# Where the low halves of x squared are made: GpSimd in SBUF, or VectorE from an accumulator's PSUM banks

**Profiler page.** The page is one execution under the profiler, slowest core; times in us unless marked ns, Lnnn a source line. Parts: engine busy times, 40 slices in busy tenths (PEclk is TensorE's granted clock), DMA queues, the critical chain, the costliest instruction groups (busy, mean ns, idle before and its releaser), DMA issues.

```text
span 287.4 us, 3915 instructions
## 1 busy us (share of the span) xinstructions
PE 265.1 (92%) x1182; PEld 214.3 (75%) x1182; DVE 206.6 (72%) x197; ACT 212.2 (74%) x224; POOL 224.7 (78%) x122
## 2 busy tenths in 40 slices
PE   1999999899979999899979997999979997999996
PEld 1996877688867887688857885788858885788885
DVE  0068598488676888688676868688667867698882
ACT  0524679577986799588977799579977799578771
POOL 5110887987889887997799797997799797997880
PEclk9999999799999999999999999999999999999999
DMA  7979874886458871886458672886368654850000
GB/s 142 197 168 209 199 164 96 201 186 146 94 117 197 178 164 37 198 187 153 111 117 201 146 164 65 202 197 148 82 145 201 145 129 100 198 123 0 2 0 0
DMA packets 31848, 39.58 MB, mean 138 GB/s; under 512 B 23248, under 2 KB 23392, under 8 KB 31712
## 3 DMA queue, kind: packets, MB, share of 16 engines
q1 hardware_dynamic: 29168, 38.42, 59.9%
q10 hardware_dynamic: 2448, 1.05, 1.9%
q0 software_dynamic: 224, 0.01, 0.1%
HBM read 5.91 MB, written 0.00 MB: 21 GB/s over the span
## 4 chain that ended last, share of the span: by engine, by line
POOL 36%; PE 22%; issue 22%; DVE 9%; ACT 7%; DMA 2%; DVEq 1%; POOLq 0%; ACTq 0%
POOL z_lo L268 23%; POOL z_hi L264 6%; POOL parts L251 6%; DVE z L398 6%; PE acc L600 5%; PE acc L596 4%; PE acc L597 4%; ACT sums L317 3%; PE acc L543 3%; PE acc L534 3%; ACT z_hi L323 2%; PE sums L525 2%; DMA x_all<-W 2%; DVE x_sum L388 1%; POOL parts L256 1%
## 5 line engine op out<-in xcount | busy, mean ns | idle before, releaser
L268 POOL TENSOR_TENSOR z_lo<-z,z_hi 128x1024 fp32r<-128x1024 f32 x64 | 153.6, 2408 | 33.7 <-ACT z_hi L323 31.2
L316 ACT ACTIVATE z_hi<-sums 128x1024 fp32r<-128x1024 f32 x64 | 65.7, 1027 | 51.7 <-DVE z L398 51.7
L403 DVE TENSOR_TENSOR z_lo<-sums,z_hi 128x1024 fp32r<-128x1024 f32 x64 | 78.1, 1221 | 35.8 <-ACT sums L317 34.8
L596 PE MATMUL acc<-z_hi,w_hi 128*128 128x512 f32 x256 | 102.2, 399 | 0.3 <-DVE w_lo L472 0.3
L597 PE MATMUL acc<-z_hi,w_lo 128*128 128x512 f32 x256 | 101.8, 398 | 0.0
L398 DVE TENSOR_TENSOR z<-sums,x_rep 128x1024 f32<-128x1024 f32 x64 | 78.0, 1218 | 21.8 <-PE sums L525 21.6
L600 PE MATMUL acc<-z_lo,w_hi 128*128 128x512 f32 x256 | 82.3, 403 | 11.9 <-POOL z_lo L268 11.9
L600 PEld LDWEIGHTS acc<-z_lo,w_hi 128*128 128x128 f32 x256 | 47.9, 191 | 27.2 <-POOL z_lo L268 17.3
L317 ACT ACTIVATE sums<-sums 128x1024 f32<-128x1024 f32 x64 | 65.5, 1024 | 0.0
L596 PEld LDWEIGHTS acc<-z_hi,w_hi 128*128 128x128 f32 x256 | 48.8, 191 | 11.6 <-DVE w_lo L472 0.6
L597 PEld LDWEIGHTS acc<-z_hi,w_lo 128*128 128x128 f32 x256 | 49.0, 191 | 11.1
(11 more groups left out here) (71 smaller groups left out, 111.9 us busy)
## 6 DMA issues: line engine op xcount, KB each, us to landing
x_rep<-x_all SPq DMA_DIRECT2D x128, 128.0 KB, 2.3
stack<-parts SPq DMA_DIRECT2D x128, 128.0 KB, 2.3
x_all<-x SPq DMA_DIRECT2D x8, 512.0 KB, 4.0
x_all<-W SPq DMA_DIRECT2D x1, 512.0 KB, 5.5
x_all<-W ACTq DMA_DIRECT2D x1, 512.0 KB, 9.3
x_all<-W ACTq DMA_DIRECT2D x1, 256.0 KB, 10.7
turns<-turns_in ACTq DMA_DIRECT2D x1, 256.0 KB, 10.4
rolls_f<-rolls_in SPq DMA_DIRECT2D x1, 128.0 KB, 10.5
```

The lines of the kernel that those rows point to most:

```text
L268: nc.gpsimd.tensor_tensor(z_lo[:, s, t, :], z[:, s, t - AC, :], z_hi[:, s, t, :].bitcast(F32), ALU.subtract).then_inc(LO[t], 1)
L316: nc.scalar.activation(z_hi[:, s, t, :], bank, ACT.Square).then_inc(rounded, 1)
L403: nc.vector.tensor_tensor(z_lo[:, s, t, :], flat(sums[:, t, :, :]), z_hi[:, s, t, :].bitcast(F32), ALU.subtract).then_inc(LO[t], 1)
L596: nc.tensor.matmul(out(h), w_hi[:, t, :], cut, start=start, stop=False)
```

**Old kernel.**

| | before |
|---|---|
| time, median of 3 runs | 288.26 us (288.02 to 289.39) |
| profiled execution: its time / its span | 289.24 us / 287.4 us |
| PE (TensorE) busy | 265.1 us (92%) |
| DVE (VectorE) busy | 206.6 us (72%) |
| ACT (ScalarE) busy | 212.2 us (74%) |
| POOL (GpSimd) busy | 224.7 us (78%) |
| DVE subtraction 128x1024 from PSUM (L403), mean | 1.221 us |
| POOL subtraction of the squares (L256), mean, 7 of them | 2.415 us |

**Task.**

```python
def cin_layer(W, b, xk, x0):
    return einsum('ohm,bhd,bmd->bod', W, xk, x0) + b[None, :, None]
h1 = cin_layer(W1, b1, x0, x0)        # x0: 512 x 32 x 64
h2 = cin_layer(W2, b2, h1, x0)        # all layers have 64 units
h3 = cin_layer(W3, b3, h2, x0)
y = concatenate([h1, h2, h3], axis=1).sum(axis=2) @ W_out + b_out
```

**Change tried.** The square of x for the next granule is written whole into the two accumulator banks that ScalarE has just read, behind a wait for that read; VectorE subtracts the rounded square from it and writes the low half to `parts`. TensorE waits for this subtraction before it starts the third chunk of the granule, which uses those banks. GpSimd's subtraction goes. For the first granule, in the setup, nothing changes.

```diff
@@ GpSimd
-            def sq_low(G):
-                pool.wait_ge(sq_done, G + 1)
-                nc.gpsimd.tensor_tensor(parts[:, 3, :].bitcast(F32R), parts[:, 3, :], parts[:, 2, :],
-                                        ALU.subtract).then_inc(sq_lo_done, 1)
...
-                    if g == 1 and not last:
-                        sq_low(G + 1)
                     low_of(n, s, AC)
@@ ScalarE
             def square_full(G):
-                nc.scalar.activation(parts[:, 3, :], x_cols(G), ACT.Square).then_inc(sq_done, 1)
+
+                act.wait_ge(uv_ready, QUADS * (G - 1) + 1)
+                act.nop(nofuse=True)
+                nc.scalar.activation(flat(acc[:, 0:HALVES, :]), x_cols(G), ACT.Square).then_inc(sq_done, 1)
...
-            square_full(0)
+            nc.scalar.activation(parts[:, 3, :], x_cols(0), ACT.Square).then_inc(sq_done, 1)
@@ VectorE
+            def sq_low(G):
+                dve.wait_ge(sq_done, G + 1)
+                nc.vector.tensor_tensor(parts[:, 3, :].bitcast(F32R), flat(acc[:, 0:HALVES, :]), parts[:, 2, :],
+                                        ALU.subtract).then_inc(sq_lo_done, 1)
...
                         sum_uv(c - 1, ns, G if g else G - 1, (g + 3) % 4)
+                    if g == 1 and not last:
+                        sq_low(G + 1)
                     if g == 3 and not last:
                         sum_x(G + 1)
@@ TensorE
                     if not (first and g < 2):
                         pe.wait_ge(uv_ready, c - 1)
+                    if g == 2 and not last:
+
+                        pe.wait_ge(sq_lo_done, G + 2)
```

**Forecast.** TensorE was taken to set the pace. Each of seven granules swaps a 1.89 us stop for 2.06 us, 1.2 us more in all, plus a few tenths for VectorE's later product: 289.6 us expected, range 288.0 to 292.3.

**Effect.** Slower: a run takes 1.5% more time than it did.

| | before | after |
|---|---|---|
| time, median (range) | 288.50 us (288.02 to 289.39), 4 runs | 292.85 us (292.04 to 293.47), 4 runs |
| ratio, 95% interval | | 1.0146 [1.0109, 1.0182] |
| span of the profiled execution | 287.4 us | 290.9 us |
| mean granted clock of TensorE in it | 0.994 | 0.971 |
| PE / DVE / ACT / POOL busy | 265.1 / 206.6 / 212.2 / 224.7 us | 266.1 / 212.9 / 213.5 / 208.8 us |

The forecast was 289.6 us, with a range of 288.0 to 292.3; the kernel became slower by 1.5%, more than the range allowed.

The account below looks back on a forecast made before the run.

Parts of the forecast that it names:

- The old stop goes: TensorE's wait for GpSimd's low half, 1.89 us late in the granule shown, should disappear in all seven granules preparing a next one.
- A new stop of 2.06 us against the old 1.89: At each granule's third chunk TensorE waits for VectorE's subtraction, starting about 145.05, 2.06 us late; the old GpSimd stop cost 1.89.
- So 0.17 us more per granule, 1.2 us in all: New stop less old stop at TensorE, 2.06 - 1.89 = 0.17 us more per granule; 1.2 us over seven granules.
- A few tenths for VectorE's later product: VectorE's product moves back some 1.1 us, ScalarE's square after it; TensorE should not feel it, but a few tenths were added.
- The strongest way to the other side: Whole square and sum of uv come earlier, VectorE's subtraction ends near 144.0: stop 1.0 us, seven granules gain 6 us, 282 us.

**Why the prediction was wrong.**

The main cause of the measured 1.5% is TensorE's clock, which the forecast did not have in its sum. The new stop of TensorE, where it waits for VectorE's subtraction in the accumulator's banks, is about as long as the old one, where it waited for GpSimd; but behind it the clock falls from 2.4 to 1.2 GHz more often. In each of two profiled runs of the changed kernel the clock fell behind three of seven stops, in the profiled run before behind one of seven. A fall makes the granule of the changed kernel 1.61 us longer (33.21 instead of 31.60 us). With spare matmuls in the stops of both kernels, so that the clock did not fall behind them, the changed kernel took 287.61 and the old one 289.25 us: without these falls the change is about 0.6% faster, not slower.

Point by point:

- **The old stop goes.** Right: no wait of TensorE for GpSimd is left in the profile after.
- **A new stop of 2.06 us against the old 1.89.** Right, by the way that was forecast: the subtraction follows the sum of uv, and TensorE's third chunk started at 145.80 instead of 143.74 us. That the last digit fits is luck: other stops were 1.94 us. The idle time of all seven stops rose from 11.9 to 13.3 us, 0.7 us of it at the first stop.
- **So 0.17 us more per granule, 1.2 us in all.** This is the step that failed, and twice. First, the price of a stop was taken to be its length, and the clock behind it was put at nothing. Two runs show that small differences in length cost more than that. With a GpSimd copy of 0.29 us added ahead of the low half that TensorE waits for in the old kernel, and nothing of the change, the stops grew by 0.26 us, 1.8 us in all, but the time rose by 3.8 us to 293.59 us (ratio 1.0157 [1.0129, 1.0186]), at a mean granted clock of 0.977 against 0.992. With one useless matmul of 0.23 us put into the new stop, whose end stayed where it was, the changed kernel took 289.19 us (ratio 0.9973 [0.9953, 0.9993]) at 0.990. So a difference of 0.2 us in the idle part of a stop, about 1.6 against about 1.8 us, was worth 1.2 to 1.7% in that last case (the changed kernel itself had ratios of 1.009 and 1.0146 in two other sets of runs), or 3.4 to 5.0 us, where the forecast gave the whole change 1.2. Second, the sum left out a second, short wait for GpSimd in each granule, which the change also removed: in the granule looked at, TensorE was 0.16 us late by it, and 0.1 us more for the restart. It shows as idle time in the row of the weight loads alone. With it the change is a gain of 0.1 us per granule before the clock, and 0.14 to 0.18 us by the distances of the stops.
- **A few tenths for VectorE's later product.** Not seen: with the subtraction ahead of the sum of uv, and the product later still, the kernel took 285.94 us. Where TensorE does not stop (squares in SBUF, subtraction on VectorE: 279.09 us) the longer queue of VectorE shows, with 4.3 us of waits in all, but for the low half of DD behind the product: with the product back in its old place, ahead of the subtraction, 3.4 us were left, and the time was 278.48 us. In the changed kernel the stop covers it.
- **The strongest way to the other side**, the subtraction ending a microsecond earlier, did not come about: it ended 2 us after the time at which TensorE was ready, as forecast. But a part of it is to be had: putting the subtraction ahead of the sum of uv saves 0.3 us of each stop, and with the clock that takes the changed kernel from 1.009 to 1.015 of the old one to 0.984 [0.978, 0.989].

What the change was a way around was not GpSimd's load but the order of its work: with the subtraction left on GpSimd, behind the low half that TensorE waits for and not ahead of it, the kernel took 276.56 us (ratio 0.9512 [0.9465, 0.9559]).

What stays open is why the clock falls behind one stop and not behind the next of the same length. In the changed kernel's two profiled runs it fell behind the third, fifth and seventh stop, of 1.81, 1.77 and 1.77 us idle in one and 1.81, 1.89 and 1.90 us in the other; it did not behind the stops between, of 1.89 and 1.89, and 1.81 and 1.77 us, nor behind the first, of 2.53 us in both, nor the second, of 1.66 and 1.74 us. So the runs show that longer stops bring more falls, but within one run the length does not tell which stop brings one.

Open is also why the setup, the same in both kernels, had a fall in some executions: in both profiled runs of the changed kernel and, of the twelve others, in one, that of the old kernel with its stop filled. So it does not need the change, but whether the change makes it more frequent was not tested. An estimate for the 3.5 us between the first two profiled spans: three falls of 1.61 us after, less the one before of about 1.2 us (32.91 against 31.74 us), 1.0 us more in the setup, and 0.14 us less in each of seven granules make 3.6 us. How the 4.35 us between the medians divide was not measured run by run, since only one run of each set has a trace.

**What to carry to other kernels.**

Price a stop of TensorE not only by its length: look at the granted clock behind it, and compare the distance between like events with and without a fall. Where a stop cannot be removed, a few spare matmuls in it, which write what is there already or add zero, can keep the clock up: here they took the changed kernel from 1.009 to 1.015 of the old one to 0.991 to 0.993, with the stop ending when it did. Shortening the stop by 0.3 us, which kept the clock up too, gained more (0.984). And before work is moved from an engine that comes too late, look at whether the order of that engine's work is the reason; here one subtraction moved down by a line gained 4.9%, and the move to another engine and memory lost 1.5%.

**What the runs showed of the hardware.**

- Longer stops were followed by more falls of the clock, but of stops of nearly the same length one was followed by a fall and another not. In the profiled runs, none of the seven stops of 1.32 to 1.76 us idle with the subtraction put first was followed by one, and none of the seven of 1.37 to 1.82 us with one spare matmul; of the stops of the changed kernel three of seven (1.66 to 1.89 us, the first 2.53), and three of seven again in its second profile; with stops of 2.20 to 2.68 us six of seven. The fall comes only when the matmuls run again: behind the stop that ends at 112.59 they start 0.23 us apart up to 113.40, and 0.41 to 0.43 us apart from there to 116.80.
- The Trainium skill ("TensorE: Matmul & The Clock Gate", section "HAM oscillation — how this bites in real kernels") says that a kernel whose matmuls wait between groups can pay for the slow clock again behind every wait; its example waits some 3 to 5 us for DMA each time. The traces here agree that it is paid again, with 1.61 us a fall in the changed kernel and 1.29 us in the old one with longer stops, but not behind every stop, and stops of 1.77 to 1.9 us on a semaphore were enough. The same page, in the section "What's actually happening", says that the chip's watch on TensorE's activity runs freely and does not start with the kernel. That would fit that like stops differ and that runs of one kernel differ (290.04 to 294.64 us), but no run here shows the watch itself.
- Up to its first change the profile gives the granted clock as 1.00, also where it is not: in the setup of the kernel before the matmuls start 0.43 us apart from 29.34 to 32.76 us, but the stretch has a clock of 1.00 (columns as above):

```profile
28.00:32.00 4.00, 3.73 (x11) 2.76 (x10) 2.16 (x5) 3.46 (x6) 2.46 (x2) 1.00 0.91 206
```

A mean clock over a whole run is therefore only a rough count of falls.
